# Scan stage: the order of dt, C columns and z, and the waits of dt x A

**Profile.** The page is one execution under the profiler, slowest core; times in us unless marked ns, Lnnn a source line. Parts: engine busy times, 40 slices in busy tenths (PEclk is TensorE's granted clock), DMA queues, the critical chain, the costliest instruction groups (busy, mean ns, idle before and its releaser), DMA issues.

```text
span 6023.5 us, 107977 instructions
## 1 busy us (share of the span) xinstructions
PE 5459.0 (91%) x30032; PEld 2132.0 (35%) x30032; DVE 4603.0 (76%) x6380; ACT 3629.9 (60%) x4222; POOL 4925.5 (82%) x2397
## 2 busy tenths in 40 slices
PE   7999998887799999888779999988878999998887
PEld 2222222455222222345522222234552222223554
DVE  6888883898688888289768888829976888882997
ACT  4676766554467676655447676665544767676454
POOL 4999995798499999589849999958984999995898
PEclk9999999998899999999889999999988999999898
DMA  3000000000300000000030000000002000000000
GB/s 71 0 0 0 0 0 1 1 0 0 71 0 0 0 0 0 1 1 0 0 71 0 0 0 0 0 1 1 0 7 64 0 0 0 0 0 1 1 0 14
DMA packets 34770, 46.75 MB, mean 8 GB/s; under 512 B 5665, under 2 KB 30369, under 8 KB 34465
## 3 DMA queue, kind: packets, MB, share of 16 engines
q1 hardware_dynamic: 34592, 44.47, 3.2%
HBM read 10.63 MB, written 8.39 MB: 3 GB/s over the span
## 4 chain that ended last, share of the span: by engine, by line
PE 74%; DVE 11%; issue 6%; ACT 5%; POOL 2%; DMA 1%; SPq 1%; DVEq 0%; ACTq 0%; POOLq 0%
PE ps L472 20%; PE ps L447 16%; PE ps L457 14%; PE ps L598 4%; PE ps L711 4%; PE ps L674 3%; DVE arena L1264 3%; DVE arena L1158 3%; PE ps L490 2%; ACT ps L1019 1%; DVE arena L1288 1%; PE ps L628 1%; PE ps L641 1%; PE ps L574 1%; PE ps L691 1%
## 5 line engine op out<-in xcount | busy, mean ns | idle before, releaser
L1158 DVE TENSOR_REDUCE arena<-ps 128x1 f32<-128x512 f32 x3840 | 2478.9, 687 | 543.1 <-PE ps L447 541.1
L918 ACT ACTIVATE arena<-ps 128x1024 f32<-128x1024 f32 x2048 | 2082.4, 1025 | 1079.7 <-PE ps L457 1045.4
L1397 POOL TENSOR_TENSOR arena<-arena 128x1024 f32<-128x1024 f32 x640 | 1509.5, 2359 | 314.3 <-ACT arena L918 212.2
L1401 POOL TENSOR_TENSOR arena<-arena 128x1024 f32<-128x1024 f32 x640 | 1550.1, 2422 | 50.2
L472 PE MATMUL ps<-arena 128*32 128x512 f32 x8192 | 1493.9, 607 | 38.5 <-POOL arena L1401 38.5
L475 PE MATMUL ps<-arena,cst 128*32 128x512 f32 x2816 | 1476.1, 607 | 0.0
L447 PE MATMUL ps<-arena 96*128 (+1 forms) x3840 | 1387.0, 385 | 23.1 <-DVEq L1177 20.7
L457 PE MATMUL ps<-arena 98*128 (+1 forms) x4096 | 1231.1, 383 | 8.4 <-ACT arena L918 5.1
L1439 POOL TENSOR_TENSOR arena<-arena 128x1024 f32<-128x1024 f32 x440 | 837.0, 1924 | 150.8 <-DVE ps L1279 146.0
L447 PEld LDWEIGHTS ps<-arena 96*128 (+1 forms) x3840 | 369.7, 96 | 1449.2 <-issue 586.9
L1019 ACT ACTIVATE ps<-ps 128x1024 f32<-128x1024 f32 x448 | 431.6, 1008 | 563.3 <-PE ps L674 562.6
(11 more groups left out here) (129 smaller groups left out, 4700.4 us busy)
## 6 DMA issues: line engine op xcount, KB each, us to landing
arena<-arena SPq DMA_DIRECT2D x192, 128.0 KB, 3.6
x<-x_in SPq DMA_DIRECT2D x16, 512.0 KB, 7.6
out<-arena SPq DMA_DIRECT2D x16, 512.0 KB, 7.2
arena<-arena SPq DMA_DIRECT2D x256, 1.0 KB
cst<-consts_in SPq DMA_DIRECT2D x1, 2000.5 KB, 8.1
arena<-raw_in SPq DMA_DIRECT2D x1, 192.0 KB, 8.2
```

The source lines that it names most:

```text
L918: nc.scalar.activation(p32[:, u % NB, :], src, ACT.Exp, scale=SCALE).then_inc(s_p32, 1)
L1158: nc.vector.tensor_reduce(mx[:, m:m + 1], ps[:, bank, :], AX.X, ALU.max).then_inc(s_red, 1)
L1397: nc.gpsimd.tensor_tensor(acc[:, g % ACCS, :], p32[:, u % NB, :], p32[:, (u + 1) % NB, :], ALU.add).then_inc(s_pair, 1)
L1401: nc.gpsimd.tensor_tensor(acc[:, g % ACCS, :], acc[:, g % ACCS, :], p32[:, (u + 2) % NB, :], ALU.add).then_inc(s_acc, 1)
```

**Timings so far.**

| what | before |
|---|---|
| median of three runs | 6026.1 us (6025.38 to 6027.1) |
| profiled execution, its own time | 6025.06 us |
| span of the profile | 6023.5 us |
| PE busy | 5459.0 us (91%) |
| DVE busy | 4603.0 us (76%) |
| ACT busy | 3629.9 us (60%) |
| POOL busy | 4925.5 us (82%) |
| L1019 ACT, exponential of one pair, x448 | mean 1008 ns |
| L1279 DVE, state times decay, x384 | mean 1228 ns, idle before 117.2 us, 115.6 of it for L1019 |
| L1439 POOL, state times C, x440 | mean 1924 ns, idle before 150.8 us |
| L674 PE, dt x A, x1792 | idle before 210.3 us |

**Task.**

```python
xz = einsum('nld,ed->nle', seq, in_proj_w);  xi, z = split(xz, 2)
xc = silu(causal_conv1d(xi) + conv1d_b)
dt, Bm, Cm = split(einsum('nld,ed->nle', xc, x_proj_w), [1, 17])
dt = softplus(einsum('nlr,dr->nld', dt, dt_proj_w) + dt_proj_b)
dA = exp(dt[..., None] * A)
dBx = dt[..., None] * Bm[:, :, None, :] * xc[..., None]
h = a * h + b;  y = sum(h * c, axis=-1)          # for each of the 8 steps
ym = (ys + D * xc) * silu(z)
out = einsum('nld,ed->nle', ym, out_proj_w)      # then group norm, silu, residual
```

**Modification.** The parts of the next block are taken in another order: both halves of dt come right behind x, then the C columns, and only then z. ScalarE's silus of z move from behind step 4 to behind step 6, with a table load of their own and one back. The C columns go ahead of the last third of the sums of steps 4 to 7. One z pair stands ahead of dt x A of step 6 on TensorE, the other behind the direct terms. The first half of the turned y moves from step 6 to behind the next block's first dt x A. dt x A waits pair by pair for the addition (or the last multiplication) that frees its two banks, where it waited for both pairs. yT gets memory of its own.

```diff
--- before.py
+++ after.py
@@ -104,7 +104,7 @@
 RB = 4
 NM = N // TC
 SLOTS = 11
-FRONT = ("conv", "turn", "x0", "x1", "z0", "z1", "d0", "d1", "c", "u0", "u1")
+FRONT = ("conv", "turn", "x0", "x1", "d0", "d1", "c", "z0", "z1", "u0", "u1")
 BACK = ("y0", "y1", "o")
 STEPS = range(1, L)
 FOLDED = ST_N // 2
@@ -137,7 +137,7 @@
         expA = sb("expA", [128, ST_N])
         negA = sb("negA", [128, ST_N, E])
 
-        ARENA = 151 * 256
+        ARENA = 153 * 256
         arena = sb("arena", [128, ARENA])
         used = [0]
 
@@ -184,7 +184,7 @@
         xcT, us, dtT = (take([2, L * 128]) for _ in range(3))
         sz = take([4, L * 128])
         dpos, mdt = take([L * 128]), take([L * 128])
-        uT, yc, yT = dpos, mdt[:, 0:TC], mdt[:, TC:2 * TC]
+        uT, yc, yT = dpos, mdt[:, 0:TC], take([TC])
         csb = take([2, L * RB * ST_N])
         ucb = take([2, 2 * 128])
         ymc, ymT = take([L * 128]), take([L * 128])
@@ -242,8 +242,8 @@
         FC1, FC2 = 0, 4
         MEAN4, VAR4 = 0, 4
         YB, BB = 4, 5
-        BANK = {"conv": 6, "turn": 7, "x0": 6, "x1": 7, "z0": 6, "z1": 7, "d0": 6, "d1": 7, "c": 6, "y0": 7,
-                "u0": 6, "u1": 7, "y1": 6, "o": 7}
+        BANK = {"conv": 6, "turn": 7, "x0": 6, "x1": 7, "d0": 6, "d1": 7, "c": 6, "z0": 7, "z1": 6,
+                "u0": 7, "u1": 6, "y0": 7, "y1": 6, "o": 7}
         GB = 7
 
         block = ctx.enter_context(nc.Block())
@@ -591,7 +591,7 @@
                     if chunk is not None:
                         pe.wait_ge(s_x2, START + G0 + chunk + 1)
                     if lo == 0:
-                        pe.wait_ge(s_fr, M * len(FRONT) + 1)
+                        pe.wait_ge(s_fr, TWO + M * len(FRONT))
                         pe.wait_ge(s_br, back_read(M - 3, "y1"))
                     for n in range(lo, hi):
                         rows = x2[:, ds(8 * S + n // 3, 8), n % 3:n % 3 + SIDE]
@@ -622,7 +622,7 @@
 
                 def z_pair(S, n):
 
-                    pe.wait_ge(s_fr, front_read(M0 + S, f"x{n}"))
+                    pe.wait_ge(s_fr, front_read(M0 + S, "c" if n else "d1"))
                     for r in range(2):
                         rows = ps[:, BANK[f"z{n}"], :].rearrange("p (t r e) -> p t r e", t=L, r=2)[:, :, r, :]
                         mm = nc.tensor.matmul(rows, yT[:, 256 * n + 128 * r:256 * n + 128 * r + 128],
@@ -630,7 +630,7 @@
                     mm.then_inc(s_fw, 1)
 
                 def dt_half(S, par, n):
-                    pe.wait_ge(s_fr, front_read(M0 + S, f"z{n}"))
+                    pe.wait_ge(s_fr, front_read(M0 + S, f"x{n}"))
                     nc.tensor.matmul(ps[:, BANK[f"d{n}"], :], w("dt"), xcT[:, par, TC * n:TC * n + TC],
                                      start=True, stop=True).then_inc(s_fw, 1)
 
@@ -654,9 +654,7 @@
                     M = M0 + S
                     if n == 0:
                         pe.wait_ge(s_u, M + 1)
-                        pe.wait_ge(s_fr, front_read(M, "c"))
-                    else:
-                        pe.wait_ge(s_br, back_read(M - 2, "y0"))
+                    pe.wait_ge(s_fr, front_read(M, f"z{n}"))
                     for t in range(4):
                         at = TC * n + 128 * t
                         mm = nc.tensor.transpose(ps[:, BANK[f"u{n}"], 128 * t:128 * t + 128], uT[:, at:at + 128], w("ident"))
@@ -667,15 +665,18 @@
                     M = M0 + S
                     if t == 1:
                         pe.wait_ge(s_dt, START + M + 1)
-                        pe.wait_ge(s_mul, START + M * 14)
-                    else:
-                        pe.wait_ge(s_add, M * 12 + 2 * (t - 1))
-                    for r in range(RB):
-                        mm = nc.tensor.matmul(ps[:, r, :], dtT[32 * r:32 * r + 32, par, 128 * t:128 * t + 128],
-                                              negA[32 * r:32 * r + 32, :, :].rearrange("p n e -> p (n e)"),
-                                              start=True, stop=True)
-                        if r % 2 == 1:
-                            mm.then_inc(s_da, 1)
+                    for pair in range(2):
+                        if t > 1:
+                            pe.wait_ge(s_add, M * 12 + 2 * (t - 2) + pair + 1)
+                        elif isinstance(M, int) and M == 0:
+                            pe.wait_ge(s_mul, START)
+                        else:
+                            pe.wait_ge(s_mul, START + M * 14 - 1 + pair)
+                        for r in (2 * pair, 2 * pair + 1):
+                            mm = nc.tensor.matmul(ps[:, r, :], dtT[32 * r:32 * r + 32, par, 128 * t:128 * t + 128],
+                                                  negA[32 * r:32 * r + 32, :, :].rearrange("p n e -> p (n e)"),
+                                                  start=True, stop=True)
+                        mm.then_inc(s_da, 1)
 
                 def direct(S, par, half, last=False):
 
@@ -742,7 +743,7 @@
                     M = M0 + S
                     pe.wait_ge(s_gate, 3 + 2 * M + n + 1)
                     if has_front:
-                        pe.wait_ge(s_fr, front_read(M + 2, "u0" if n else "d1"))
+                        pe.wait_ge(s_fr, front_read(M + 2, f"u{n}"))
                     pe.wait_ge(s_br, back_read(M - 1, "o"))
                     for t in range(4):
                         at = TC * n + 128 * t
@@ -776,13 +777,13 @@
                     xi_half(0, n)
                 fc2(4)
                 for n in range(2):
-                    z_pair(0, n)
+                    dt_half(0, 0, n)
                 fc1(6)
-                for n in range(2):
-                    dt_half(0, 0, n)
+                c_columns(0, 0)
                 fc2(5)
-                c_columns(0, 0)
+                z_pair(0, 0)
                 b_columns(0, 0)
+                z_pair(0, 1)
                 fc1(7)
                 fc2(6)
                 for n in range(2):
@@ -813,19 +814,18 @@
                         sum_4567(S - 1, other, 1, 5)
                     if not last:
                         for n in range(2):
-                            z_pair(S + 1, n)
+                            dt_half(S + 1, other, n)
                     decay_rates(S, par, 5)
                     if not last:
-                        for n in range(2):
-                            dt_half(S + 1, other, n)
+                        c_columns(S + 1, other)
                     if not first:
                         sum_4567(S - 1, other, 5, FOLDED)
                     if not last:
-                        c_columns(S + 1, other)
+                        z_pair(S + 1, 0)
                     decay_rates(S, par, 6)
-                    if not first:
-                        turn_y(S - 1, 0, not last)
                     direct(S, par, 0)
+                    if not last:
+                        z_pair(S + 1, 1)
                     sum_23(S, par, 0, 3)
                     if not last:
                         b_columns(S + 1, other)
@@ -836,6 +836,7 @@
                         decay_rates(S + 1, other, 1)
                     sum_23(S, par, 3, 5)
                     if not first:
+                        turn_y(S - 1, 0, not last)
                         turn_y(S - 1, 1, not last)
                     sum_23(S, par, 5, FOLDED)
                     sum_1(S, par)
@@ -978,17 +979,19 @@
                 def turned_rows(S):
                     nc.scalar.activation(yT[:, :], front(S, "turn"), ACT.Copy).then_inc(s_fr, 1)
 
-                def silus(S, par):
+                def silus_x(S, par):
                     for n in range(2):
                         nc.scalar.activation(xcT[:, par, TC * n:TC * n + TC], front(S, f"x{n}"), ACT.Silu,
                                              bias=vec("conv1d_b")).then_inc(s_fr, 1)
+                    nc.scalar.preload_act_table_set("natural_log_exp_and_others")
+
+                def silus_z(S):
                     if not (isinstance(S, int) and S < 4):
                         act.wait_ge(s_gate, 2 * (M0 + S) - 3)
                     for n in range(2):
                         to = gates_of(S).rearrange("p (t x) -> p t x", t=L)[:, :, 64 * n:64 * n + 64]
                         nc.scalar.activation(to, front(S, f"z{n}").rearrange("p (t x) -> p t x", t=L),
                                              ACT.Silu).then_inc(s_fr, 1)
-                    nc.scalar.preload_act_table_set("natural_log_exp_and_others")
 
                 def dt_parts(S):
 
@@ -1035,10 +1038,11 @@
                 mlp(4, 0)
                 turned_rows(0)
                 mlp(5, 1)
-                silus(0, 0)
+                silus_x(0, 0)
                 dt_parts(0)
                 soft_dt(0)
                 c_rows(0, 0)
+                silus_z(0)
                 nc.scalar.preload_act_table(ACT.Gelu)
                 mlp(6, 0)
                 mlp(7, 1)
@@ -1055,22 +1059,22 @@
                         turned_rows(S + 1)
                     decays(S, 4)
```

(24 more changed lines are left out.)

**Effect.** Change in run time: +2.4%.

The changed kernel takes 6173.5 us (median of four runs, 6169.18 to 6177.15), the kernel before 6025.7 us (6025.27 to 6027.1): a ratio of 1.0243, 95% interval 1.023 to 1.0256. It is slower by 147.7 us.

A forecast was written before the change was run, and what follows sets the result against it. It took a relay of TensorE, ScalarE and VectorE to bound a middle block. 24 middle blocks x 1.7 = 41 us, less some 10 us in first and last blocks, gave 6057 us, range 6012 to 6098.

The forecast's parts named there:

- The direction and the place: Middle blocks, inputs of step 6: held up by sums behind the C columns; chance of a slower kernel 0.68.
- The step that failed: TensorE before step 6: 1308.3 + 1.9 (C columns) + 2.75 (sums) = 1313.0 against 1312.3, so inputs 0.7 us later.
- The read of dt: ScalarE in middle blocks: ReLU of dt's first half ends near 1308.3 instead of 1309.75, dt x A ready at about 1305.1.
- The first blocks of the images: First and last blocks: pairwise waits have room there and take some 10 us off the total.
- The gain at step 5: VectorE in middle blocks: step 5 starts without its wait for the exponential, 1.14 us earlier.
- The z pair ahead of the turned u: TensorE, between direct terms and turned u: one new z pair, half of 1.99 us, with VectorE already awaiting the copy.
- the way that would have come out faster: C columns don't delay sums; the 1.14 us outweigh the z pair by 0.2 to 0.3 us a block: 6009 us; faster: 0.19.
- The turned y behind step 1: Turn y moved behind step 1 costs about what the earlier first pair saves there.
- The pairwise waits: Middle blocks: little help, since TensorE is busy with convolution and sums when the first pair is free.
- The rival that wasn't it: Experiments' rival, ScalarE behind step 6: table loads set the length; without them up to 72 us less; no chance given.

**Why the prediction had the direction right and the size wrong.**

The main cause: in the changed kernel the C columns stand ahead of the last third of the sums on TensorE, so in each middle block (neither the first nor the last of an image) TensorE waits 3.18 us for ScalarE to read the first half of dt; its granted clock then falls to 0.50, and the sums that VectorE's inputs of step 6 need end 4.3 us later than before, counted from step 4. With the sums alone put back ahead, the kernel took 6056.9 us against 6173.5 with the change and 6025.7 before: 116.6 of the 147.7 us.

- **The direction and the place were right.** It was forecast that the inputs of step 6 would wait for the sums, because the C columns now stand ahead of them and wait for dt. In the changed kernel these inputs wait 5.16 us for the sums, where they had no wait before. The forecast was 6057 us, with 6012 to 6098; the measured time was 6173.5.
- **The step that failed: the C columns and the sums were added at their old durations.** The forecast put 1.90 + 2.75 us behind the read of dt, as the kernel before has them, and so 0.7 us of delay at step 6. In the changed kernel the C columns took 3.68 and the sums 4.25 us, because TensorE came out of an empty stretch at a granted clock of 0.50. With three filler matmuls in that stretch, order and waits unchanged, the clock stayed at 1.00, the two groups took 2.00 and 2.81 us, and the kernel took 6100.7 us: 72.8 us of the miss is the clock. The Trainium skill, in "TensorE: Matmul & The Clock Gate", Part 1, says that TensorE's clock has the two levels of 1.2 and 2.4 GHz and that the level follows how busy the engine has been recently; the windows here agree, with 1.00 before and 0.50 behind the empty stretch.
- **The trace of before had the sign.** Before dt x A of step 1, TensorE stood 3.92 us in the kernel before, and behind it the clock was low (that row, then windows with the granted clock third from the end):

```profile
1325.61 1.84 PE L674 MATMUL ps<-negA,arena 32*128 32x512 f32 x8 [3.92 <-DVE arena L1279]
...
1322.94:1324.94 2.00, 0.00 (x0) 0.00 (x0) 2.00 (x3) 0.70 (x1) 1.92 (x2) 1.00 0.00 0
1324.94:1326.94 2.00, 1.33 (x8) 0.34 (x8) 2.00 (x3) 0.00 (x0) 2.00 (x2) 0.74 0.00 0
1326.94:1328.94 2.00, 2.00 (x8) 1.29 (x5) 1.42 (x4) 1.48 (x2) 2.00 (x2) 0.50 0.00 0
```

  The forecast's own figures put an empty stretch between dt x A of step 5 and the C columns, from about 1305.7 to 1308.3, and didn't ask what the clock does behind it.
- **The read of dt was put half a microsecond too early.** The forecast had the exponentials of step 5 start 0.6 us behind the start of dt x A; in the traces they start 1.17 us behind it (1330.44 to 1331.61 in the changed kernel, 1297.47 to 1298.64 at step 4 before). So the C columns started 9.1 us behind VectorE's multiplication of step 4 (1325.67 to 1334.76) and not 8.5. With the fillers, so at the full clock, the inputs of step 6 came 13.8 us behind that multiplication (1315.19 to 1328.95) against 12.55 before (1299.77 to 1312.32): 1.2 us of delay where 0.7 was forecast. The rows of the kernel before:

```profile
1297.47 1.14 PE L674 MATMUL ps<-negA,arena 32*128 32x512 f32 x8
...
1298.64 1.93 ACT L1019 ACTIVATE ps<-ps 128x1024 f32<-128x1024 f32 x2 [3.22 <-PE ps L674]
...
1299.77 2.36 DVE L1279 TENSOR_TENSOR ps<-ps,arena 128x1024 f32<-128x1024 f32 x2 [0.41 <-ACT ps L1019]
```

- **The first blocks of the images gave nothing back.** The forecast took 10 us off for first and last blocks, by the pairwise waits. The four last blocks did become shorter, 173.2 us against 181.6 before from VectorE's multiplication of step 1 to that of step 7. But the four first blocks became longer, 225.6 us against 211.9 from the multiplication of step 1 to that of the next block. The traces show the C columns there too behind an empty stretch of 3.2 us, at a granted clock of 0.50. With the pairwise waits alone in the kernel before, the first block of the first image took 52.52 us against 52.54.
- **The gain at step 5 was right and didn't matter.** 1.14 us of waiting were to go; 0.95 went, and VectorE stood it again, and more, one step later.
- **The z pair ahead of the turned u: right.** 1.0 us was forecast; 0.87 us more lie between the inputs of step 6 and the next block's first inputs. That is read from the trace, not isolated. In the way that would have come out faster, the forecast left 0.2 to 0.3 us a block after this pair; 1.14 less half of 1.99 is 0.14, so that its 6009 us should have been 6012.
- **The turned y behind step 1: the forecast had it cancel against the earlier first pair; on average the trace puts 0.65 us a middle block there.** That is the added time from the next block's first inputs to its step 2. TensorE is at the low clock there as well. This was not isolated either.
- **The pairwise waits: little help in the middle blocks, as forecast.** By themselves in the kernel before they gave 6022.6 us, a ratio of 0.9994 (0.9984 to 1.0003).
- **The rival that wasn't it.** The added table loads are 2 x 1.283 us of ScalarE a block. With z copied instead of put through silu, so that both loads go away and the gate is z itself, the kernel took 6172.5 us: ScalarE waits for TensorE behind them anyhow. The Trainium skill's "ScalarE activation tables: per-element evaluation and per-set limits", section "What a function is on this engine", gives 1283 ns for a load; every load in this trace took 1283 ns.

That the sums put back give 6056.9 us, next to the 6057 forecast for the whole change, is chance: the forecast had counted a delay by the C columns in it.

**What to carry to other kernels.**

Before moving work out of a wait on TensorE, ask what had filled that wait: the work that is left behind may start in an empty stretch, and then it is to be costed at the clock that the trace shows behind such stretches, not at its old duration. Put the part that needs nothing ahead of the part that waits for another engine, when both stand next to each other in an in-order stream. If no useful work fits into such a gap, fillers of no use can pay: here 2.84 us of zero matmuls in each middle block gave 72.8 us back.

**What was not expected of the hardware.**

In a program whose TensorE is busy for 91% of its span, the granted clock was still at 0.50 for some 6 us behind a stretch of 3.18 us without a matmul, and it shows in the total of all blocks: the 1024 C and B matmuls went from 121.9 to 171.1 us. With three matmuls of zero columns in that stretch the granted clock stayed at 1.00, so columns of zeros held it here.
